# Soft mixture of slots: the two loops over row tiles and the loop of stores are written out

### What is the reference?

```python
def _L1_ffn_ref(x, phi_w, phi_b, expert_w, expert_b):    # x: layer-normed rows
    n, p = 64, 32                                        # experts, slots of each
    logits = (jnp.einsum('tzd,ed->tze', x, phi_w) + phi_b).reshape(t, z, n, p)
    D = jax.nn.softmax(logits, axis=3)                   # over the slots of an expert
    C = jax.nn.softmax(logits, axis=2)                   # over the experts
    X_tilde = jnp.einsum('tznp,tzd->npd', D, x)          # first pass over the rows
    ...                                                  # clip, layer norm, tanh
    Y_tilde = jnp.einsum('npd,ndH->npH', X_tilde, expert_w) + expert_b[:, None, :]
    return jnp.einsum('tznp,npH->tzH', C, Y_tilde)       # second pass over the rows

x = x + _L1_ffn_ref(_layernorm(x, axis=-1), ...)
```

### Which lines change?

The two loops over tiles become Python loops, so that every step is emitted with its tile number as a constant: addresses and semaphore values are constants, and no register is computed and no branch is taken. The same holds for the loop of stores on SyncE. The order of the work on each engine, the buffers and the waits stay as they were.

```diff
@@ tiles_in_pairs
             for n in range(4):
                 step(n, n % 2)
-            with eng.Fori(2, ROW_TILES // 2 - 1) as i:
+            for i in range(2, ROW_TILES // 2 - 1):
                 step(2 * i, 0)
                 step(2 * i + 1, 1)
             for n in range(ROW_TILES - 2, ROW_TILES + lag):
@@ tiles_in_threes
             for n in range(4):
                 step(n, n % 3)
-            with eng.Fori(0, (ROW_TILES - 7) // 3) as i:
+            for i in range((ROW_TILES - 7) // 3):
                 for j in range(4, 7):
                     step(3 * i + j, j % 3)
             for n in range(ROW_TILES - 3, ROW_TILES + lag):
@@ stores of the second pass
-                    store(0)
-                    with sp.Fori(1, ROW_TILES) as n:
+                    for n in range(ROW_TILES):
                         store(n)
                     sp.wait_ge(stored, 16 * ROW_TILES)
```

### Where does the old version spend its time?

One profiled execution on the slowest core, in us unless ns is written; L12 is line 12 of the kernel. 1 busy time (PEld: TensorE's weight loads), 2 busy tenths in 40 slices (PEclk: granted clock), 3 DMA queues, 4 the chain that ended last, 5 costly groups with the idle time before them and its releaser, 6 DMA issues. The chain is left out here.

```text
span 4398.5 us, 71293 instructions
## 1 busy us (share of the span) xinstructions
PE 3972.4 (90%) x24296; PEld 2392.6 (54%) x24408; DVE 3135.4 (71%) x4729; ACT 2277.7 (52%) x3560; POOL 1962.4 (45%) x1490
## 2 busy tenths in 40 slices
PE   4888888867997899999999999999997999899999
PEld 1544444545896433333333333333334888789998
DVE  4666666644222588777877878777877999889998
ACT  1555445556664555555555555555554333345554
POOL 1000000025600655555555555555421999844444
PEclk8999999998998899999999999999998999999999
DMA  3222222241322000000000000000002000000000
GB/s 75 32 31 31 31 31 31 31 157 49 120 77 78 10 5 5 5 5 5 5 5 6 6 6 6 6 6 5 1 1 67 0 0 0 10 16 8 8 8 9
DMA packets 87889, 108.77 MB, mean 25 GB/s; under 512 B 14577, under 2 KB 59633, under 8 KB 87153
## 3 DMA queue, kind: packets, MB, share of 16 engines
q1 hardware_dynamic: 79426, 88.34, 8.7%
q0 software_dynamic: 8192, 16.79, 1.3%
HBM read 41.13 MB, written 37.75 MB: 18 GB/s over the span
## 5 line engine op out<-in xcount | busy, mean ns | idle before, releaser
L1761 ACT ACTIVATE c_probs<-c_ps_scores,c_shift,c_key_scale 128x512 f32<-128x512 f32 x1024 | 741.1, 774 | 660.3 <-PE c_ps_scores L1821 660.3
L449 DVE TENSOR_REDUCE a_neg_max<-a_ps_max 128x1 f32<-128x384 f32 (+3 forms) x704 | 428.9, 638 | 264.3 <-PE a_ps_max L580 259.7
L1575 POOL TENSOR_TENSOR c_square<-c_raw 128x512 f32<-128x512 f32 x238 | 268.5, 1128 | 763.9 <-ACT c_raw L1778 763.9
L1821 PE MATMUL c_ps_scores<-c_queries,c_keys 64*128 64x512 f32 x2048 | 582.4, 645 | 15.2 <-issue 15.2
L1582 POOL TENSOR_TENSOR c_inverse<-c_norm,c_power 128x8 f32<-128x8 f32 x256 | 555.1, 2168 | 13.3 <-DVE c_norm L1670 7.2
L1835 PE MATMUL c_ps_out<-c_probs,c_v 128*64 128x512 f32 x2048 | 553.1, 618 | 1.2 <-DVE c_outT L1710 1.1
L1704 DVE RECIPROCAL c_rsum<-c_ps_sum 128x512 f32<-128x512 f32 x128 | 429.7, 3357 | 135.7 <-PE c_ps_sum L1845 135.1
L1821 PEld LDWEIGHTS c_ps_scores<-c_queries,c_keys 64*128 64x128 f32 x2048 | 154.6, 185 | 371.6 <-ACT c_probs L1761 207.2
L511 ACT ACTIVATE a_probs<-a_ps_st 128x768 f32<-128x768 f32 x256 | 207.5, 811 | 285.0 <-PE a_ps_st L593 285.0
L578 PE MATMUL a_ps_max<-a_heads_k,a_heads_q 128*128 128x128 bf16 (+3 forms) x992 | 272.6, 313 | 68.0 <-DVE a_neg_max L449 35.4
L2424 POOL TENSOR_TENSOR d_weights<-d_expd,d_total 128x2048 f32<-128x2048 f32 x64 | 231.9, 3624 | 179.9 <-DVE d_total L2460 179.9
(11 more groups left out here) (284 smaller groups left out, 8606.2 us busy)
## 6 DMA issues: line engine op xcount, KB each, us to landing
a_heads_q<-a_parts_q SPq DMA_DIRECT2D x192, 64.0 KB
a_heads_k<-a_parts_k SPq DMA_DIRECT2D x192, 64.0 KB
b_sorted_rows<-b_nothing SPq DMA_DIRECT2D x46, 256.0 KB, 3.1
b_w_in<-b_sorted_rows SPq DMA_DIRECT2D x46, 256.0 KB, 2.9
routed_given<-b_w_in SPq DMA_DIRECT2D x46, 256.0 KB, 2.0
out_dram<-x_rows SPq DMA_DIRECT2D x64, 64.0 KB, 1.5
b_w_in<-in_w_W SPq DMA_DIRECT2D x1, 2048.0 KB, 10.1
b_w<-in_w_W SPq DMA_DIRECT2D x8, 256.0 KB
```

Source lines behind the costliest of these rows:

```text
L449: nc.vector.tensor_reduce(neg_max[:, qt, h:h + k], ps_max[:, u % 2, 0:k * cols].rearrange("p (h c) -> p h c", c=cols), AX.X, ALU.max, nega ...
L1575: nc.gpsimd.tensor_tensor(square[i % 2][:, :], raw[i % RAWS][:, :], raw[i % RAWS][:, :], ALU.mult).then_inc(square_ready, 1)
L1761: nc.scalar.activation(probs[pair % 2][:, kt, odd, :], ps_scores[:, 2 * half + odd, :], ACT.Exp, bias=shift[:, h:h + 1], scale=key_scale[p ...
L1821: last = mm(ps_scores[:, 2 * half + odd, :], keys[par][own, pair, kt * P:(kt + 1) * P], queries[par][own, pair, :], start=True, stop=True)
```

### What were the times without the change?

| | |
|---|---|
| time, median of 3 (lowest, highest) | 4401.15 us (4397.65, 4401.3) |
| profiled execution, its own time | 4400.27 us |
| its span in the trace | 4398.5 us |
| instructions in the span | 71293 |
| busy, share of the span | PE 90%, VectorE 71%, ScalarE 52%, GpSimd 45% |
| mean granted TensorE clock | 0.974 of full speed |
| first pass, 3600 to 3700 us | PE 99.07, VectorE 96.72, ScalarE 34.63, GpSimd 98.51 us busy of 100 |
| second pass, 4100 to 4200 us | PE 99.62, VectorE 92.52, ScalarE 53.06, GpSimd 49.18 us busy of 100 |
| instruction fetch queues | 2.82 MB in 172 packets, 0.81 MB in 99 packets |

### Faster or slower?

The edit hardly moved the run time (-0.24%).

The changed kernel takes 4390.19 us (median of 20 executions, 4383.67 to 4398.08) against 4400.79 us (20 executions, 4397.18 to 4404.13) of the kernel before: ratio 0.9976, 95% interval 0.9969 to 0.9983. That is 10.6 us less. The profiled execution took 4386.74 us with a span of 4384.9 us, near the fast end of its executions, so its trace shows a little more gain (13.6 us of span) than the median.

What follows compares the result with a forecast made beforehand. VectorE was taken to set the pace of both passes of the last stage; 7.6 us and 5.5 to 8.4 us sum to 13.1 to 16.0 us, so 14 off 4401.15 us gave 4387 us, range 4381 to 4396.

Steps and rivals of the forecast that it cites:

- The mechanism: Last stage, both passes: writing out the loops removes back edge and tile-number arithmetic from VectorE's own sequence, 13.1 to 16.0 us.
- both terms of the sum: Last stage: 7.6 us from the first pass and 5.5 to 8.4 us from the second, together 13.1 to 16.0 us.
- the back edge of VectorE's loop: End of each loop iteration in both passes: 0.40 us in the first, 0.19 to 0.29 us in the second.
- First pass: Last stage, loop of 19 iterations of three tiles: 0.40 us saved an iteration, 7.6 us in all.
- Second pass: Last stage, loop of 29 iterations of two tiles: 0.19 to 0.29 us saved an iteration, 5.5 to 8.4 us.
- The strongest way to a slower kernel: Both passes: fetching long written-out code starves an engine, costing about 20 us, giving 4407 us; chance of slower 0.05.
- The loop of stores: Stores running beside the work of the last stage: writing out their loop brings nothing.

### Why was the prediction right, and where it was off?

The forecast was 4387 us, faster by 14 us; the kernel became 10.6 us faster, 4390.19 us, inside the range of 4381 to 4396 us. The mechanism held; both terms of the sum were a little too large: 13.1 to 16.0 us were forecast for the two passes, 11.8 us came.

**The main cause, as forecast: the back edge of VectorE's loop, and of no other.** The prediction said that VectorE sets the pace of both passes and that the loop's end delays VectorE's own sequence. With the loops written out on VectorE alone the kernel took 4387.85 us, against 4401.43 us of the kernel before beside it. Written out on every engine but VectorE it took 4405.62 us and kept the 439.6 us of the first pass. GpSimd, TensorE and ScalarE still branch in the first of these, without any cost in time: the first pass took 432.8 us there and 432.7 us with all of them written out. In VectorE's waits of the first pass the cost stands as 18 idle times with no releaser, of 0.17 to 0.20 us; with what they delay, they made an iteration 0.40 us longer. The cost is the back edge's and not that of tile numbers in registers: inside an iteration the loop's half tiles take 3.32 us and its second tile 8.14 us, as they do with VectorE written out. What of the back edge costs most, the jump or the register work behind it, was not tried apart.

Why VectorE pays and GpSimd does not can be read from the trace, though no run tested it. On VectorE the loop's end (an add and a compare-and-branch) starts together with a reciprocal of 0.35 us, and the next maximum comes 0.52 to 0.55 us after the reciprocal's start, where 0.27 us is usual. Where the loop is left and the branch does not jump, it is 0.27 us too, so the add and the compare alone delay nothing. On GpSimd, with its loop kept, the compare-and-branch of each back edge of the first pass is recorded while an operation of 1.9 us runs, and no idle time follows.

The Trainium skill, "Advanced Engine Details and Errata", section "Control Flow Timing", gives a figure for a part of this, about 108 ns for a compare-and-branch. Forty-six back edges (18 and 28) at that figure would be 5 us, an estimate from that page. The page's figure is for the branch alone; the whole back edge costs 0.40 us in the first pass and 0.29 us in the second by the traces, roughly three to four times as much, and the measurement decides.

**First pass: 7.6 us forecast, 6.8 us measured.** The term was read from six written-out half tiles at the pass's beginning, 19.90 us against 20.30 us in the loop, times 19. Two things made it smaller. A loop of 19 iterations goes back 18 times. And the pace of the first written-out tiles could not be kept: GpSimd, at 6.65 us a tile, is a little slower than VectorE at 6.63 us. In the loop it caught up at each back edge, where it waited 0.30 us; without the edge it falls behind until it is the limit. In the changed kernel it is busy 400.00 of 400 us between 3400 and 3800, and in the later part of that stretch half tiles come at 3.31 and 3.34 us in turn, where the first ones came at 3.32. That GpSimd is the limit there is read from this trace; no run made it faster.

**Second pass: 5.5 to 8.4 us forecast, 5.0 us measured.** The forecast left open whether a freed tile takes the 8.14 us of the loop's second tile or the 8.19 us of the step that leaves the loop. It is the longer, 8.20 us, and a loop of 29 iterations goes back 28 times. The reason for the longer tile was not seen. The change kept the waits of the program, but not the instructions that carry them: in TensorE's written-out code a semaphore instruction of its own waits for VectorE's subtraction, ahead of the matmul that closes the cycle; in the loop that matmul waits for it itself. The 8.19 us at the loop's exit were this price already, since those steps were written out before the change too. With the wait for the rows moved to an earlier matmul, which does away with the semaphore instruction, and all else written out as in the change, tiles took 8.14 us, the pass 510.3 us instead of 514.1 us, and the kernel 4386.24 us. So the change lost 3.7 us of what it could have brought. The cycle is still VectorE's, closed by those logit matmuls, though TensorE is shown busy 100% of the time between 3900 and 4300 us: the ends of matmuls are modelled, and the handoff was hidden under them.

**The strongest way to a slower kernel, code that is fetched as it runs, did not come.** The forecast priced it at 20 us. It read TensorE's 9.2 us of idle time without a releaser in the expert stage as a possible lack of code; that idle time is 9.2 us after the change too, and nothing like it appeared in the two passes. The change fetches 46 packets more of code on the first instruction queue, and both passes are free of idle times without a releaser on TensorE. With the one wait moved, written-out code on every engine ran each tile of the second pass in the 8.14 us of the loop's best. The Trainium skill, "Runtime: NRT & Kernel Launch", section "Instruction fetch mechanics", says that the sequencer streams long straight code and that crossing a block is mostly hidden; these traces agree.

**The loop of stores** was forecast to bring nothing. It was not tried by itself; with the stores written out beside everything but TensorE's loops, the second pass took the same 510.9 us as with VectorE written out alone.

**What stays open.** The trace of the changed kernel shows 12.2 us less between its marks in the stage, the median 10.6 us. Executions of the changed kernel scatter by 14.4 us, those of the kernel before by 7 us. Single traces of kernels that are alike ahead of the stage differ there by up to 6.8 us, so the missing 1.6 us may lie there; whether the longer program has a part in it was not settled.

### What carries over to other kernels?

When a loop is written out, try it first on the engine that sets the pace, and on that engine alone: here it gave the whole gain, and the other engines' long code gave nothing or cost time. Find the price of the back edge by the distance between two starts of the same instruction, across the edge and inside an iteration, and not by idle times with no releaser: TensorE had more of these in the first pass than VectorE and gained nothing, and VectorE in the second pass had none and gained 0.29 us an iteration. Then ask which engine has the least idle time left when the edge is gone, for the gain may end there. Written-out code can also change which instruction carries which wait: see that the instruction that closes the critical cycle carries itself the wait that ends last, and put waits that are long fulfilled on an earlier instruction.

### What was not expected of the hardware?

A semaphore instruction ahead of one matmul, which took over the wait that ends last, made the handoff from VectorE to TensorE 0.06 us longer (1.33 against 1.27 us from the start of the subtractions), 3.7 us over 61 tiles. A wait of its own ahead of the matmul for a semaphore long reached, as in the loop, cost nothing (1.28 us, median of 58 tiles). The Trainium skill, "Perfetto Trace Analysis", section "Identifying Dependency Chains", says that an instruction that waits on several engines may get extra semaphore instructions ahead of it. The trace of the changed kernel agrees: it records such an instruction, waiting for the subtraction, ahead of the first logit matmul of each of these tiles.

The back edge of a loop cost VectorE 0.40 us in the first pass and 0.29 us in the second. Its visible idle time was 0.17 to 0.20 us in the first and none in the second: the rest is later starts of the next instructions. On the other engines it cost nothing, not even on GpSimd, which was busy 400.00 of 400 us in the first pass with its loop kept.
